# Heads paired in the two halves of TensorE's array, with fp32r queries and keys, in the attention of a ViT block

## The edit

Queries and keys are cut into two fp32r parts in place of three bf16 parts, stored once in float32, and loaded as three products of parts (48 partitions) for each of two heads, one in partitions 0 to 63 and one in 64 to 127. Maxima tiles are now made in pairs of heads, one in each half of the array and in a bank of its own; each matmul waits for its own bank. Tiles on the diagonal get their mask by two further bf16 matmuls per head (weights from `pick`, 64 columns of `mask` for each block), and VectorE reduces them plainly. Narrow tiles share a bank: there are 38 tiles a step in place of 48, 30 of them filled with 512 columns and 8 with 384. The 19 pairs are spread over the units by `A_SLOTS`. Scores are made for two heads in the two halves as well. `mask` and `pick` are built on GpSimd and copied to the upper partitions by DMA, as are the rows of ones.

```diff
-SLOTS = 6
+SLOTS = 3
 SR = SLOTS * DK
+HALF = 64
...
-        qkp = sb("qkp", [P, 4, PARTS, CH], BF16)
-        rest = sb("rest", [P, 4, CH])
+        qk2 = sb("qk2", [P, 4, 2, CH], F32R)
...
-                    sp.wait_ge(part3, 4 * j + m + 1)
-                    sp.dma_start(S["qk"][m // 2, j, :, m % 2].rearrange("a p n -> p a n"), qkp[:, m])\
-                        .then_inc(qk_st[m], 16)
...
-                    nc.scalar.copy(qkp[:, m, 0, :], ps_p[:, m % 2, :]).then_inc(part1, 1)
+                    nc.scalar.copy(qk2[:, m, 0, :], ps_p[:, m % 2, :]).then_inc(part1, 1)
...
             def cut_qk(j):
-
-
-                def rest_of(m):
+                for m in range(4):
                     dve.wait_ge(part1, 4 * j + m + 1)
-                    nc.vector.tensor_tensor(rest[:, m, :], ps_p[:, m % 2, :], qkp[:, m, 0, :],
+                    nc.vector.tensor_tensor(qk2[:, m, 1, :], ps_p[:, m % 2, :], qk2[:, m, 0, :].bitcast(F32),
                                             ALU.subtract).then_inc(rest1, 1)
-
-                rest_of(0)
-                for m in range(4):
-                    dve.wait_ge(rest1, 4 * j + m + 1)
-                    nc.vector.tensor_copy(qkp[:, m, 1, :], rest[:, m, :]).then_inc(part2, 1)
-                    if m < 3:
-                        rest_of(m + 1)
-                    dve.wait_ge(part2, 4 * j + m + 1)
-                    nc.vector.tensor_tensor(qkp[:, m, 2, :], rest[:, m, :], qkp[:, m, 1, :],
-                                            ALU.subtract).then_inc(part3, 1)
...
-    A_WIDTH = {(qb, kc): CH if qb // 4 > kc else P * (qb % 4 + 1) for qb in range(8) for kc in range(qb // 4 + 1)}
-    by_width = {w: [(*tile, hh) for tile, width in A_WIDTH.items() if width == w * P for hh in range(HG)]
-                for w in (1, 2, 3, 4)}
-    A_SLOTS = [[by_width[w].pop() for w in ((1, 4, 3, 4, 4) if c0 == 0 else (2, 4, c0 // P))]
-               for _, _, c0 in B_UNITS]
-    A_TILES = [tile for slot in A_SLOTS for tile in slot]
-    A_FIRST = [sum(len(slot) for slot in A_SLOTS[:u]) for u in range(UNITS)]
+    FULL = [("full", qb, j) for qb in range(4, 8) for j in range(2)]
+    WIDE = [("diag", qb, j) for qb in (3, 7, 2, 6) for j in range(2)]
+    BOTH = [("diag", 1, None), ("diag", 5, None), ("diag", 0, None)]
+    KINDS = {"f": FULL, "w": WIDE, "b": BOTH}
+    A_SLOTS = [[KINDS[kind].pop() for kind in kinds]
+               for kinds in ("fw", "f", "f", "b", "fw", "fw", "fw", "fw", "fw", "ww", "b", "b")]
+    A_TILES = [(*slot, e) for slots in A_SLOTS for slot in slots for e in range(2)]
+    A_FIRST = [2 * sum(len(slots) for slots in A_SLOTS[:u]) for u in range(UNITS)]
...
-    Q_PART = [0, 0, 0, 1, 1, 2]
-    K_PART = [0, 1, 2, 0, 1, 0]
+    Q_PART = [0, 0, 1]
+    K_PART = [0, 1, 0]
     NB = 4
-    LOADS = 2 * SLOTS + 1
+    LOADS = 4 * SLOTS + 1
...
+        def before(t):
+
+            return t - NA if t >= NA else max(x for x in range(len(A_TILES)) if x % NA == t) - len(A_TILES)
+
+        def by_half(tile):
+
+            return tile[:].rearrange("p q (e j) -> p q e j", e=2)
+
+        def a_width(qb):
+
+            return P * (qb % 4 + 1)
...
-                        src = S["qk"][w, bass.ds(2 * b, 2), part[slot], k // 2,
-                                      64 * (k % 2):64 * (k % 2) + 64, :]
-                        sp.dma_start(st[DK * slot:DK * slot + DK].rearrange("d c h n -> d c (h n)"),
-                                     src.rearrange("c (d h) n -> d c (h n)", h=HG)).then_inc(loaded[k], 16)
+                        for e in range(2):
+                            row = HALF * e + DK * slot
+                            first = HALF * (k % 2) + 32 * e
+                            src = S["qkr"][w, part[slot], k // 2, first:first + 32, bass.ds(SEQ * b, SEQ)]
+                            sp.dma_start(st[row:row + DK].bitcast(F32), src.rearrange("(d j) n -> d j n", j=2))                                .then_inc(loaded[k], 16)
...
+            for st in kst:
+                for e in range(2):
+                    row = HALF * e + SR
+                    sp.dma_start(st[row:row + PARTS].bitcast(F32).rearrange("p j n -> p (j n)"), ones[:])\
+                        .then_inc(masks_in, 16)
...
-                for t, (qb, kc, hh) in enumerate(A_TILES):
-                    w = A_WIDTH[qb, kc]
-                    dst = mx[:, k % 2, max_slot(qb, kc), hh:hh + 1]
-                    src = ps_a[:, t % NA, 0:w]
-                    ready = len(A_TILES) * n + t + 1
-                    if qb // 4 == kc:
-                        wait_alone(dve, passed, a_ready, ready)
-                        nc.vector.tensor_tensor_reduce(src, src, mask[:, CH - w:], 1.0, NEG,
-                                                       ALU.add, ALU.max, dst).then_inc(a_read, 1)
+                for t, (kind, qb, j, e) in enumerate(A_TILES):
+                    bank = ps_a[:, t % NA]
+                    dve.wait_ge(a_ready, len(A_TILES) * n + t + 1)
+                    if kind == "full":
+                        dst, src = mx[:, k % 2, qb + 4, 2 * e + j:2 * e + j + 1], bank
+                    elif j is not None:
+                        dst, src = mx[:, k % 2, qb, 2 * e + j:2 * e + j + 1], bank[:, 0:a_width(qb)]
+                    elif qb:
+                        dst, src = mx[:, k % 2, qb, 2 * e:2 * e + 2], bank.rearrange("p (j n) -> p j n", j=2)
                     else:
-                        dve.wait_ge(a_ready, ready)
-                        nc.vector.tensor_reduce(dst, src, AX_X, ALU.max).then_inc(a_read, 1)
+                        dst = mx[:, k % 2, 0:8:4, 2 * e:2 * e + 2]
+                        src = bank.rearrange("p (q j n) -> p q j n", q=2, j=2)
+                    nc.vector.tensor_reduce(dst, src, AX_X, ALU.max).then_inc(a_read, 1)
...
-            def a_tile(n, k, t):
-
-                qb, kc, hh = A_TILES[t]
-                w = A_WIDTH[qb, kc]
-                if not (isinstance(n, int) and n == 0 and t < NA):
-                    pe.wait_ge(a_read, len(A_TILES) * n + t - NA + 1)
-                nc.tensor.matmul(ps_a[:, t % NA, 0:w],
-                                 qst[k][0:SR, qb // 4, hh, P * (qb % 4):P * (qb % 4) + P],
-                                 kst[k][0:SR, kc, hh, 0:w], start=True, stop=True).then_inc(a_ready, 1)
+            def a_pair(n, k, t):
+
+                kind, qb, j, _ = A_TILES[t]
+                banks = [ps_a[:, x % NA] for x in (t, t + 1)]
+                wide = a_width(qb)
+                if kind == "full":
+                    parts = [(qb, j, 0, 0, CH)]
+                elif j is not None:
+                    parts = [(qb, j, 0, qb // 4, wide)]
+                elif qb:
+                    parts = [(qb, i, wide * i, qb // 4, wide) for i in range(2)]
+                else:
+                    parts = [(q, i, P * (q // 2 + i), q // 4, P) for q in (0, 4) for i in range(2)]
+                last = [None, None]
+                for x, (q, i, at, kc, w) in enumerate(parts):
+                    for e in range(2):
+                        if x == 0 and not (isinstance(n, int) and n == 0 and t + e < NA):
+                            pe.wait_ge(a_read, len(A_TILES) * n + before(t + e) + 1)
+                        rows = slice(HALF * e, HALF * e + SR)
+                        last[e] = nc.tensor.matmul(banks[e][:, at:at + w],
+                                                   qst[k][rows, i, P * q:P * q + P],
+                                                   kst[k][rows, i, CH * kc:CH * kc + w], start=x == 0, stop=kind == "full",
+                                                   skip_group_check=True)
+                if kind != "full":
+                    copies = CH // wide if j is None else 1
+                    for half in range(2):
+                        for e in range(2):
+                            rows = slice(HALF * e, HALF * e + HALF)
+                            at = wide - P + HALF * half
+                            out = banks[e][:, 0:copies * wide].rearrange("p (s n) -> p s n", s=copies)[:, :, at:at + HALF]
+                            last[e] = nc.tensor.matmul(out, pick[rows, half, :], mask[rows, half, 0:copies, :],
+                                                       start=False, stop=True, skip_group_check=True)
+                for e in range(2):
+                    last[e].then_inc(a_ready, 1)
...
                 for hh in heads:
-                    j, i = divmod(hh - heads[0], len(heads) // 2)
-                    last = nc.tensor.matmul(ps_s[:, pair_bank(k, at), j, i * (CH - c0):(i + 1) * (CH - c0)],
-                                            kst[k][0:SR + PARTS, kb // 4, hh, P * (kb % 4):P * (kb % 4) + P],
-                                            qst[k][0:SR + PARTS, c, hh, c0:], start=True, stop=True)
+                    j, e = divmod(hh, 2)
+                    at = (j - heads[0] // 2) * (CH - c0)
+                    rows = slice(HALF * e, HALF * e + SR + PARTS)
```

(115 more changed lines are left out.)

10 lines of the change are left out of this document (3 added, 7 removed).

## The program it belongs to

```python
h = tok_ref(x, ...)                      # pixel unshuffle, w1, gelu, w2, layer norm
q, k, v = proj(q_heads), proj(k_heads), proj(v_heads)   # of layernorm(h); (16, 16 heads, 1024, 16)
scores = jnp.einsum('bhqd,bhkd->bhqk', q, k) * scale
scores = jnp.where(causal, -jnp.inf, scores)            # causal = triu(ones, k=1)
attn = jax.nn.softmax(scores, axis=-1)
out = jnp.einsum('bhqk,bhkd->bhqd', attn, v)
h = h + out.transpose(0, 2, 1, 3).reshape(B, S, D_MODEL) @ output_proj.T
h = h + ffn_ref(layernorm(h))
```

## Where the time went without the edit

| | |
|---|---|
| time, median of 3 runs | 3810.07 us (3808.64 to 3814.43) |
| the profiled execution, its own time | 3812.77 us |
| its span | 3810.5 us |
| granted TensorE clock, mean | 0.975 |
| busy: TensorE matmuls / weight loads | 3519.2 us (92%) / 1963.3 us (52%) |
| busy: VectorE / ScalarE / GpSimd | 3247.0 us (85%) / 2066.8 us (54%) / 1345.2 us (35%) |

### Profiler output for the unedited kernel

How to read it: one execution, slowest core, us unless ns; L and a number is a source line. 1 busy time by engine, 2 the same in 40 slices (tenths; PEclk the granted TensorE clock), 3 DMA queues, 4 the chain that set the end, 5 groups by cost and what they waited for, 6 DMA issues and landing times. The chain is left out here.

```text
span 3810.5 us, 84541 instructions
## 1 busy us (share of the span) xinstructions
PE 3519.2 (92%) x23080; PEld 1963.3 (52%) x23080; DVE 3247.0 (85%) x8290; ACT 2066.8 (54%) x2694; POOL 1345.2 (35%) x1750
## 2 busy tenths in 40 slices
PE   8999999999958999999999999999999899687998
PEld 7888888888842333333333333333333588232444
DVE  7888888887858889888888888888988598797998
ACT  2332223322213667667666676666766422686876
POOL 3444444444441222222222222222122244564777
PEclk9999999999977999999999999999999999899999
DMA  2222222222245445455455554545543587000333
GB/s 90 100 87 84 96 100 100 100 80 91 96 112 94 80 76 94 83 86 91 78 93 83 87 90 78 91 84 84 93 76 60 174 285 255 6 0 12 110 110 121
DMA packets 202633, 363.12 MB, mean 95 GB/s; under 512 B 22912, under 2 KB 123008, under 8 KB 202240
## 3 DMA queue, kind: packets, MB, share of 16 engines
q1 hardware_dynamic: 202496, 361.79, 41.0%
HBM read 208.08 MB, written 152.04 MB: 95 GB/s over the span
## 5 line engine op out<-in xcount | busy, mean ns | idle before, releaser
L724 ACT ACTIVATE p_prob<-p_ps_s 128x1024 f32<-128x1024 f32 (+2 forms) x1280 | 1145.5, 936 | 543.8 <-PE p_ps_s L868 542.7
L782 DVE CUSTOM_DVE_ANT_0 p_ps_a<-p_ps_a,p_mask 128x128 f32<-128x128 f32 (+3 forms) x2048 | 975.6, 511 | 179.8 <-PE p_ps_a L845 165.4
L845 PE MATMUL p_ps_a<-p_k,p_q 96*128 96x512 bf16 (+3 forms) x3072 | 888.9, 336 | 74.6 <-DVE p_mx L782 44.6
L689 POOL TENSOR_SCALAR_AFFINE_SELECT p_prob<-p_prob 128x512 f32<-128x512 f32 x512 | 324.9, 635 | 1399.5 <-ACT p_prob L724 1399.1
L845 PEld LDWEIGHTS p_ps_a<-p_k,p_q 96*128 96x128 bf16 x3072 | 292.0, 97 | 868.3 <-DVE p_mx L782 600.0
L868 PE MATMUL p_ps_s<-p_q,p_k 99*128 99x512 bf16 (+3 forms) x3072 | 708.4, 328 | 16.3 <-ACT p_mrow L713 5.7
L786 DVE TENSOR_REDUCE p_mx<-p_ps_a 128x1 f32<-128x512 f32 x1024 | 696.1, 686 | 30.1 <-PE p_ps_a L845 25.5
L884 PE MATMUL p_ps_o<-p_prob,p_v 128*17 128x512 f32 (+3 forms) x6144 | 651.1, 493 | 2.6 <-ACT p_osb L733 2.3
L868 PEld LDWEIGHTS p_ps_s<-p_q,p_k 99*128 99x128 bf16 x3072 | 275.4, 98 | 146.9 <-ACT p_mrow L713 20.9
L1331 PE MATMUL p_ps_gu<-yt,wgt 128*128 (+3 forms) x768 | 235.0, 388 | 69.4 <-DVE p_z L1440 31.9
L375 PE MATMUL p_ps_y<-p_w2h,p_gh 128*128 128x256 f32 x1024 | 291.7, 285 | 0.7 <-DVE p_gl L288 0.7
(11 more groups left out here) (171 smaller groups left out, 6011.4 us busy)
## 6 DMA issues: line engine op xcount, KB each, us to landing
scratch_qk<-p_qkp SPq DMA_DIRECT2D x128, 384.0 KB, 2.6
p_q<-scratch_qk SPq DMA_DIRECT2D x384, 128.0 KB, 4.3
p_k<-scratch_qk SPq DMA_DIRECT2D x384, 128.0 KB, 7.2
scratch_h<-p_h SPq DMA_DIRECT2D x64, 512.0 KB, 3.9
scratch_o<-p_osb SPq DMA_DIRECT2D x128, 256.0 KB, 4.7
p_o<-scratch_o SPq DMA_DIRECT2D x32, 1024.0 KB, 7.1
p_h<-scratch_h SPq DMA_DIRECT2D x64, 512.0 KB, 4.5
scratch_v<-p_vsb SPq DMA_DIRECT2D x32, 544.0 KB, 3.6
```

Of the source, the lines that this page charges most:

```text
L689: nc.gpsimd.affine_select(out=part, in_=part, compare_op=ALU.is_ge, fill=0.0, base=0, pattern=[[0, HG], [1, P]], channel_multiplier=-1).th ...
L724: nc.scalar.activation(prob[u % NP][:, heads[0]:heads[-1] + 1, c0:] .rearrange("p (a b) n -> p a b n", a=2), ps_s[:, pair_bank(k, at), :, ...
L782: nc.vector.tensor_tensor_reduce(src, src, mask[:, CH - w:], 1.0, NEG, ALU.add, ALU.max, dst).then_inc(a_read, 1)
L845: nc.tensor.matmul(ps_a[:, t % NA, 0:w], qst[k][0:SR, qb // 4, hh, P * (qb % 4):P * (qb % 4) + P], kst[k][0:SR, kc, hh, 0:w], start=True, ...
```

## On the chip

Slower: a run takes 3.5% more time than it did.

The change made the kernel slower: 3982.84 us as the median of four runs (3926.36 to 4069.05), against 3810.0 us before. That is 4.5% more. The ratio of 1.0353, with a 95% interval of 1.0267 to 1.044, counts only the two faster of the four runs (3926.36 and 3964.57 us). The runs spread by 3.6%, and their order is that of their mean granted clocks: 0.951, 0.938, 0.925 and 0.904 from the shortest to the longest. The profiled one is the longest (4069.05 us). A second set of runs of the same kernel gave 3992.71 us (3981.46 to 4020.73, ratio 1.0503).

The account below looks back on a forecast made before the run. VectorE, with pauses for banks, was to bound an attention step at 26.4 us, 1.5 less, 93 us over 62 steps; token stage 10 us less, masks and rows of ones 5 us more: 3712 us, range 3640 to 3800.

Parts of the forecast that it names:

- VectorE's work falls to about 22 us a step: Attention: masked tiles of 721 ns become plain reductions at about 0.6 us, 30 of 512 columns and 8 of 384.
- The halves overlap: Attention: if head pairs overlap in the array's halves as value products do, maxima and scores fall from 15.4 to 7.7 us.
- Loads of fp32r weights don't stand in the way, since they follow each other at 0.11 us in the token stage: Attention's paired products: fp32r weight loads take 0.19 us each but still follow each other at 0.11 us, so are no obstacle.
- TensorE then needs some 18 to 19 us a step: Attention: with halves overlapping and mask products adding about 1.5 us, TensorE needs 18 to 19 us and VectorE becomes the bound.
- The second half of a pair waits for the bank: 4.4 us of idle on VectorE, 26.4 us a step: Attention: bank waits and mask products in 11 of 19 pairs idle VectorE about 4.4 us; a step takes 26.4 us, 1.5 less.
- The token stage gains 10 us, since TensorE bounds it: Token stage: eight fewer VectorE operations a chunk, but TensorE bounds the stage, so only 10 us less.
- Slower if the pauses lower the clock, about 3930 us: Attention: halves don't overlap or pauses lower the clock; TensorE needs about 30 us a step, total about 3930; slower given 0.16.

## Review

### Why the prediction was wrong

It forecast 3712 us, a gain of a fortieth; the kernel took 3982.84 us, 4.5% more than the 3810 before. The main cause of the measured outcome is the type of the operands: queries and keys that TensorE reads as fp32r in the attention. With them read as bf16 (the lower bits left out) and all else as changed, the kernel took 3704.5 us, 0.9714 of the time before, against 3993 us for a repeat of the change. fp32r costs in two ways: a step at full clock is 29.65 us in place of 27.19, and the clock drops to its lower level for part of the attention, where 0.86 to 0.93 was granted in place of 0.99. A step is one image and four heads; over the 63 steps that the trace of the repeat shows from end to end, these two are 155 and 108 us, of a difference of 288.

- "VectorE's work falls to about 22 us a step": it fell from 25.13 us, but to 22.96. A reduction of 512 columns was put at 0.6 us, and took 0.64 (690.2 us busy for 1081 of them). That is 60 us over 63 steps.
- "The halves overlap": right. Two products of 512 columns in the two halves take 0.50 us with their latency, where one alone takes 0.40 us if its weight load began ahead of it and 0.49 if not.
- "Loads of fp32r weights don't stand in the way, since they follow each other at 0.11 us in the token stage": this is the step that failed first. That held for a stream of products over the whole array. In short bursts of one product in each half, the mean weight load was about 0.2 us and a diagonal pair was ready 0.62 us after it began; with bf16, whose loads took 0.09 us, it was 0.49. From the second head of a full pair (tiles below the diagonal, without mask) to the values it was 0.65 us against 0.55. Such differences lie in a loop that passes every unit, a twelfth of a step (2.99 us once round with fp32r, 2.78 with bf16), and over a step they make 2.45 us, some 155 us over 63 steps. The Trainium skill, page "TensorE: Matmul & The Clock Gate", section "Weight-path perf modes — Fast Weight Load (FWL) and DoubleRow", says that the fast way of loading weights is used for 128 columns of a type that isn't FP32. It doesn't name fp32r; the trace agrees if fp32r counts as FP32 there, with 192 to 208 ns a load for fp32r against 94 for bf16.
- "TensorE then needs some 18 to 19 us a step": its columns would take 16.2 us (38,900 at 2.4 GHz), but in bursts that wait for each other it was busy 26.94 us of a step, and 23.75 with bf16. So VectorE did not become a bound that is busy all but 4.4 us: the loop through both engines set the step.
- "The second half of a pair waits for the bank: 4.4 us of idle on VectorE, 26.4 us a step": the wait was seen, and for bf16 its size too. There VectorE was idle 27.18 - 22.80 = 4.38 us, and the 0.8 us by which the step is longer than forecast are its work. With fp32r it was idle 29.63 - 22.96 = 6.67 us, and these 2.3 us more are the loop's part of what fp32r costs. Without the mask products a step took 28.28 us in place of 29.65, 1.37 us less, of which 0.85 are their own columns.
- "The token stage gains 10 us, since TensorE bounds it": mis-sized. It gained 60 us (first maxima tile reduced at 1076 us, 1136 before), and with two VectorE operations on each query or key tile put back it was reduced at 1141 us. TensorE was busy 95% of that stage before (807.3 of 850 us), and that hid that its transposes waited, 42.3 us in 25 chunks, on GpSimd and through it on VectorE; after the change this wait came once, 9.0 us.
- "Slower if the pauses lower the clock, about 3930 us", given 16 in 100: the time was near, the reason half right. The clock did fall. But pauses are not enough: with bf16 operands TensorE paused more, 3.4 us of a step of 27.2, at a clock of 0.99; and with the pauses filled by more fp32r products in one half, TensorE 95% busy, the attention was still granted 0.92 and the kernel took 4011.83 us. Nor was it the length of the step: without the mask products, at 28.28 us, 0.86 was granted. With the pauses filled by bf16 products over the whole array it was 0.98, but the filling made the step longer (30.56 us), and the time was 3970.52 us. The Trainium skill, page "TensorE: Matmul & The Clock Gate", section "Part 1: The HAM clock gate", says that the clock follows how busy TensorE has been; here the busy time and the count of columns don't order the clocks, and the measurement decides. In the profiled run of the change the half clock made 196 us, in its repeat (31.37 - 29.65) x 63 = 108 us.

That the bf16 reading came so near to the forecast, 3704.5 us for 3712, is luck in part. Its 63 steps gained 51 us where 93 were forecast, what lies ahead of them 63 us where 5 were, and what lies behind lost 9.

Why fp32r products go with a lower clock here, and whether they do so because of the half array or would over the whole one too, stays open: fp32r outside the halves was not tried in this stage. The token stage streams it over the whole array at 0.99, but with hardly a pause (836.63 of 850 us busy).

### What to carry to other kernels

A stream's pace is no proof for a burst: take the cost of a weight load or a first product from a place with the same dependences, and add it once for each passing of the loop that sets the step. When a change makes TensorE do less, look at the granted clock before counting the gain, and try the type of the operands by itself; reading the upper halves of the same words as bf16 is a quick way to price fp32r with nothing else moved. An engine that is busy 95% of a stage can still wait in every round for a chain through a second engine; relieving that one (VectorE, 82% busy, in the token stage) can be worth more than the shares say.

### What the runs showed of the hardware that was not expected

- Columns in a step (a pair in the two halves counted once), over the columns that the step's length allows at 2.4 GHz, don't order the clocks: 54 to 55% gave 0.86 to 0.93 (fp32r in halves), 60% gave 0.99 (bf16 in halves), 65% gave 0.92 (more fp32r in one half), 64% gave 0.98 (bf16 over the whole array added).
- A fall lasted some 36 us (2226 to 2262 us in the profiled run after) with TensorE busy nearly all of it, and the profiles of two executions of the same kernel differ in how many of the 63 steps were granted 1.00, 24 and 33; its first four runs spread by 3.6%, and with bf16 operands four runs lay within 0.2%.
- bf16 read at every second element, 4 bytes apart, streamed about as fast as in the packed layout before: 395 ns on average for 512 columns with the latency, 384 before.
